# Normalising batch by batch beside the turning, and sampling points in float32, in a two-layer vision tower

### Which function is being tuned?

```python
q_feat = bilinear_sample(feature_map, ref)            # 8 x 1024 x 64
queries = q_feat @ W_q.T
h = gelu(layer_norm(q_feat @ W_o1 + b_o1, ln_g, ln_b))   # 16 wide
off = (h @ W_o2 + b_o2).reshape(B, Nq, NHEAD, 2) * OFFSET_SCALE
sampling_points = ref + off * scale                   # then the sampled attention
...
h = h + attn0(layernorm(h))
h = h + moe0(layernorm(h))     # router on layernorm(h), 8 experts
h = h + attn1(layernorm(h))    # one head
x = layernorm(h)
x = x + gqa(rmsnorm(x, ln1_w))
x = x + moe1(rmsnorm(x, ln2_w))
```

### Which lines change?

Three things are done. A class `Normal` takes the place of `normalise` in the two expert layers and in the second attention: it works on one batch at a time inside the block that doubles, turns and stores. The cast of K to bfloat16 goes from DVE to POOL. The sampling points drop the bfloat16 splits: features, hidden values and weights stay float32, two tiles are turned at once, and the output weights become block-diagonal, so one product serves eight tiles; patches have four buffers instead of two, and their first four loads are issued ahead of the weights.

```diff
+class Normal:
+        self.names = [] if rms else ["sum", "mean", "cen"]
+        self.after = ["ssq", "rstd", "out"] + ["weighted"] * (weight is not None) + ["one"] * one + ["biased"] * (bias is not None)
...
+    def root(self, act, b):
+        need(act, self.ready, 1)
+        need(act, self.ln, self.at(b, "ssq"))
+        self.nc.scalar.activation(self.of(self.std, b), self.of(self.ssq, b), ACT.Sqrt, bias=self.eps[:],
+                                  scale=1.0 / C).then_inc(self.rooted, 1)
...
+    def done(self, eng, b):
+        need(eng, self.ln, self.at(b, self.after[-1]))
...
 # normalised_channels (second attention); gates() has the same two loops
+        def _(dve):
+            dve.wait_ge(loaded, 16)
+            norm.centre(dve, 0)
+            for b in range(B):
+                if b + 1 < B:
+                    norm.centre(dve, b + 1)
+                norm.spread(dve, b)
+                norm.finish(dve, b)
...
+            norm.square(act, 0)
             for b in range(B):
                 if b + 1 < B:
-                    double(b + 1)
-                need(act, turned, b + 1)
-                nc.scalar.copy(K_all[:, at(b)], p_t[b % 2][:]).then_inc(kept, 1)
+                    norm.square(act, b + 1)
+                norm.root(act, b)
+                if b > 0:
+                    keep(b - 1)
+                need(act, turned, b - 1)
+                norm.done(act, b)
+                nc.scalar.copy(xt[b % 2][:], V_all[:, b * T:(b + 1) * T, :].unsqueeze(2).broadcast_to([P, T, 2, C])).then_inc(doubled, 1)
+            keep(B - 1)
...
 # sampling_points
+            sp.dma_start(f_ref[:], d["f_ref"]).then_inc(loaded, 16)
+            for b in range(NB):
+                fetch(b)
+            for r in range(2):
+                sp.dma_start(w_qo[r * C:(r + 1) * C], d["w_qo"]).then_inc(loaded, 16)
...
+            dve.wait_ge(loaded, 16 * NL)
...
-                    split(nc.vector, parts, NF * b + 2 + 1, x_p[0][:, :, 0:C], x_p[0][:, :, C:P],
-                          x_p[1][:, :, C:P], feat[:], rest[:])
-                    nc.vector.tensor_copy(x_p[1][:, :, 0:C], x_p[0][:, :, 0:C]).then_inc(parts, 1)
+                tt(half[:], x[:, :, 0:2], x[:, :, 2:4], ALU.add).then_inc(halved, 1)
+                need(dve, halved, b + 1)
+                need(dve, x_turned, b - 1)
+                tt(feat[b % 2][:], half[:, :, 0], half[:, :, 1], ALU.add).then_inc(summed, 1)
...
-            split(nc.vector, step, at["lin"], part(0), part(1), part(2), h[:], h_rest[:])
-            for k, src in ((3, 0), (4, 1), (5, 0)):
-                nc.vector.tensor_copy(part(k), part(src)).then_inc(step, 1)
...
+            for b in range(B):
+                mm = nc.tensor.transpose(p_h[b // (B // 2)][:, b % (B // 2)],
+                                         h[:, b * T:(b + 1) * T].rearrange("p t g -> p (t g)"), ident[:])
...
+                mm = nc.tensor.matmul(p_o[b // (B // 2)][:, b % (B // 2)], h_T[:, b], w_o2[:].rearrange("p t g -> p (t g)"),
+                                      start=True, stop=True)
```

More of the change, by code:

```diff
@@ L248, in _, with __init__, at, set_eps @@
                 beside(pool)
-def channel_major(nc, tag, ident, V_all, K_all, K_bf):
+class Normal:
+    def __init__(self, nc, m, x, out, rms=False, weight=None, bias=None, one=False):
+        self.nc, self.x, self.out, self.rms, self.weight, self.bias, self.one = nc, x, out, rms, weight, bias, one
+        self.sq = [m.sb(f"sq{u}", [P, T, C]) for u in range(2)]
+        self.mean, self.ssq, self.std = (m.sb(n, [P, NT]) for n in ("mean", "ssq", "std"))
+        self.eps = m.sb("eps", [P, 1])
+        self.ready, self.ln, self.squared, self.rooted = (m.sem(n) for n in ("eps_set", "ln", "squared", "rooted"))
+        self.names = [] if rms else ["sum", "mean", "cen"]
+        self.after = ["ssq", "rstd", "out"] + ["weighted"] * (weight is not None) + ["one"] * one + ["biased"] * (bias is not None)
+        self.order = [n for b in range(B) for n in
+                      ([(b, k) for k in self.names] if b < 1 else []) +
+                      ([(b + 1, k) for k in self.names] if b + 1 < B else []) + [(b, k) for k in self.after]]
+    def at(self, b, name):
+        return self.order.index((b, name)) + 1
+    def set_eps(self):
+        self.nc.gpsimd.memset(self.eps[:], EPS_RMS if self.rms else EPS).then_inc(self.ready, 1)
+    def of(self, v, b):
+        return v[:, b * T:(b + 1) * T]
+    def centre(self, dve, b):
+        if self.rms:
+            return
+        x, mean = self.of(self.x, b), self.of(self.mean, b)
+        self.nc.vector.tensor_reduce(mean, x, AX.X, ALU.add).then_inc(self.ln, 1)
+        need(dve, self.ln, self.at(b, "sum"))
+        self.nc.vector.tensor_scalar(mean, mean, 1.0 / C, None, ALU.mult).then_inc(self.ln, 1)
+        need(dve, self.ln, self.at(b, "mean"))
+        self.nc.vector.tensor_tensor(self.of(self.out, b), x, mean.unsqueeze(2).broadcast_to([P, T, C]),
+                                     ALU.subtract).then_inc(self.ln, 1)
+    def square(self, act, b):
+        if not self.rms:
+            need(act, self.ln, self.at(b, "cen"))
+        if b >= 2:
+            need(act, self.ln, self.at(b - 2, "ssq"))
+        self.nc.scalar.activation(self.sq[b % 2][:], self.of(self.x if self.rms else self.out, b),
+                                  ACT.Square).then_inc(self.squared, 1)
+    def spread(self, dve, b):
+        need(dve, self.squared, b + 1)
+        self.nc.vector.tensor_reduce(self.of(self.ssq, b), self.sq[b % 2][:], AX.X, ALU.add).then_inc(self.ln, 1)
+    def root(self, act, b):
[3 more added lines that the diff above has]
+                                  scale=1.0 / C).then_inc(self.rooted, 1)
+    def finish(self, dve, b):
+        tt = self.nc.vector.tensor_tensor
+        std, out = self.of(self.std, b), self.of(self.out, b)
+        need(dve, self.rooted, b + 1)
+        self.nc.vector.reciprocal(std, std).then_inc(self.ln, 1)
+        need(dve, self.ln, self.at(b, "rstd"))
+        tt(out, self.of(self.x, b) if self.rms else out, std.unsqueeze(2).broadcast_to([P, T, C]),
+           ALU.mult).then_inc(self.ln, 1)
+        if self.weight is not None:
+            need(dve, self.ln, self.at(b, "out"))
+            tt(out, out, self.weight[:].unsqueeze(1).broadcast_to([P, T, C]), ALU.mult).then_inc(self.ln, 1)
+        if self.one:
+            need(dve, self.ln, self.at(b, "out"))
+            self.nc.vector.memset(out[:, :, 0:1], 1.0).then_inc(self.ln, 1)
+        if self.bias is not None:
+            x = self.of(self.x, b)
+            tt(x, x, self.bias[:].unsqueeze(1).broadcast_to([P, T, C]), ALU.add).then_inc(self.ln, 1)
+    def done(self, eng, b):
+        need(eng, self.ln, self.at(b, self.after[-1]))
@@ L253, in channel_major, with normalised_channels @@
+def normalised_channels(nc, tag, ident, x, bias_row, V_all, K_all, K_bf):
     with ExitStack() as ctx:
         m = Scope(nc, ctx, tag + "n")
+        bias = m.sb("bias", [P, C])
         xt = [m.sb(f"xt{u}", [P, T, 2, C]) for u in range(2)]
         p_t = [m.ps(f"p_t{u}", [P, S]) for u in range(2)]
-        doubled, turned, kept, cast = (m.sem(n) for n in ("doubled", "turned", "kept", "cast"))
+        loaded, doubled, turned, kept, cast = (m.sem(n) for n in ("loaded", "doubled", "turned", "kept", "cast"))
+        norm = Normal(nc, m, x, V_all, bias=bias, one=True)
@@ L259, in channel_major, with _ @@
         block = m.block()
         at = lambda b: slice(b * S, (b + 1) * S)
+        @block.sync
+        def _(sp):
+            sp.dma_start(bias[:], bias_row.broadcast_to([P, C])).then_inc(loaded, 16)
+        @block.gpsimd
+        def _(pool):
+            norm.set_eps()
+            for b in range(B):
+                need(pool, kept, b + 1)
+                nc.gpsimd.tensor_copy(K_bf[:, at(b)], K_all[:, at(b)]).then_inc(cast, 1)
+            need(pool, cast, B)
+        @block.vector
+        def _(dve):
[6 more added lines that the diff above has]
+                norm.finish(dve, b)
+            norm.done(dve, B - 1)
@@ L262, in _, with keep @@
         @block.scalar
         def _(act):
[L264 to L269, removed]
+            def keep(b):
+                need(act, turned, b + 1)
+                nc.scalar.copy(K_all[:, at(b)], p_t[b % 2][:]).then_inc(kept, 1)
+            norm.square(act, 0)
             for b in range(B):
@@ L285, in _ @@
                 mm.then_inc(turned, 1)
[L287 to L292, removed]
 def attention(nc, tag, H, hid, ident, ident_bf, A_all, W_aug, V_all, Q_all, K_all, K_bf, A_row=None, masks=None):
@@ L1079, in _, with sampling_points @@
             taken_by_now(dve, "out", B - 1, 1)
-def sampling_points(nc, tag, d, ident_bf, Q_all, I_all, F_all):
+def sampling_points(nc, tag, d, ident, Q_all, I_all, F_all):
     G = 16
     N = C + G
+    NB = 4
+    HT = T // 2
     with ExitStack() as ctx:
         m = Scope(nc, ctx, tag + "s")
-        patch = [m.sb(f"patch{u}", [P, T, 4, C]) for u in range(2)]
```

(213 more changed lines are left out.)

17 lines of the change are left out of this document (5 added, 12 removed).

### Where does the old version spend its time?

One profiled execution on the slowest core, in us unless ns is written; L12 is line 12 of the kernel. 1 busy time (PEld: TensorE's weight loads), 2 busy tenths in 40 slices (PEclk: granted clock), 3 DMA queues, 4 the chain that ended last, 5 costly groups with the idle time before them and its releaser, 6 DMA issues. The chain is left out here.

```text
span 2961.0 us, 37263 instructions
## 1 busy us (share of the span) xinstructions
PE 2445.5 (83%) x13417; PEld 950.0 (32%) x13462; DVE 2197.5 (74%) x3293; ACT 1351.5 (46%) x2203; POOL 654.8 (22%) x726
## 2 busy tenths in 40 slices
PE   3233899999999999999999649589569988659997
PEld 3221333333333333333333243222123333323332
DVE  7587899999999999999866434556676765257776
ACT  3212455555555555555555434444325545523332
POOL 1176433334333333331000020000212221100000
PEclk8555999999999999999999859789779999779998
DMA  3033111111111111110000000000000000000001
GB/s 115 26 103 94 56 46 49 53 44 54 48 46 56 44 51 51 44 52 21 1 1 1 1 5 1 1 1 1 1 4 2 1 1 1 1 18 1 1 1 29
DMA packets 50498, 83.43 MB, mean 28 GB/s; under 512 B 23240, under 2 KB 33480, under 8 KB 50320
## 3 DMA queue, kind: packets, MB, share of 16 engines
q0 software_dynamic: 24576, 67.14, 7.8%
q1 hardware_dynamic: 25744, 13.96, 1.8%
HBM read 78.24 MB, written 2.10 MB: 27 GB/s over the span
## 5 line engine op out<-in xcount | busy, mean ns | idle before, releaser
L1658 ACT ACTIVATE l0a_ex<-l0a_p_s 128x512 f32<-128x512 f32 x1024 | 555.9, 594 | 595.6 <-PE l0a_p_s L1522 592.3
L1819 DVE TENSOR_REDUCE l0a_down<-l0a_p_m 128x1 f32<-128x1024 f32 x512 | 625.2, 1221 | 138.8 <-PE l0a_p_m L1505 138.2
L1445 POOL DMA_INDIRECT tkd_patch<-pixels,tk_I_all x512 | 507.8, 992 | 714.8 <-DVE tkd_half L1729 573.0
L1534 PE MATMUL l0a_p_z<-l0a_ex,l0a_V_two 128*64 128x512 f32 x2048 | 553.7, 619 | 0.2 <-ACT l0a_ex L1658 0.2
L1522 PE MATMUL l0a_p_s<-l0a_q_full,l0a_K_two 64*128 64x512 f32 x2048 | 527.1, 593 | 10.2 <-ACT l0a_ex L1658 10.2
L994 DVE TENSOR_REDUCE q1a_part<-q1a_p_r 128x4 f32<-128x512 f32 x288 | 180.5, 685 | 87.4 <-remote 22.5
L1505 PE MATMUL l0a_p_m<-l0a_K_bf,l0a_q_bf 64*128 64x512 bf16 x1024 | 202.9, 393 | 25.8 <-DVE l0a_down L1819 25.8
L1522 PEld LDWEIGHTS l0a_p_s<-l0a_q_full,l0a_K_two 64*128 64x128 f32 x2048 | 198.4, 191 | 35.9 <-ACT l0a_ex L1658 20.8
L934 ACT ACTIVATE q1a_ex<-q1a_p_s 128x1024 f32<-128x1024 f32 (+1 forms) x192 | 145.5, 808 | 136.2 <-PE q1a_p_s L873 135.2
L2192 PE MATMUL m1e_p_a<-m_X_all,m1e_w_in 64*128 64x512 f32 x352 | 179.8, 624 | 17.9 <-DVE m1e_spread L2293 17.0
L1505 PEld LDWEIGHTS l0a_p_m<-l0a_K_bf,l0a_q_bf 64*128 64x128 bf16 x1024 | 49.5, 93 | 437.8 <-issue 239.8
(11 more groups left out here) (415 smaller groups left out, 3403.0 us busy)
## 6 DMA issues: line engine op xcount, KB each, us to landing
tks_patch<-patches SPq DMA_DIRECT2D x8, 1024.0 KB, 5.6
tkd_patch<-pixels,tk_I_all POOLq DMA_INDIRECT x512
l0a_q_full<-l0a_shift SPq DMA_DIRECT2D x128, 4.0 KB
out_tokens<-g_hid SPq DMA_DIRECT2D x1, 2048.0 KB, 11.1
m1e_w_in<-w SPq DMA_DIRECT2D x2, 340.0 KB
q1a_Q_all<-q1a_shift SPq DMA_DIRECT2D x32, 4.0 KB
m1e_w<-w SPq DMA_DIRECT2D x1, 320.0 KB
l1a_q_full<-l1a_shift SPq DMA_DIRECT2D x16, 4.0 KB
```

What stands on the lines that cost most here:

```text
L1445: nc.gpsimd.indirect_dma_start(out=patch[r][:, n, :], out_offset=None, in_=d["pixels"], in_offset=bass.IndirectOffsetOnAxis(ap=I_all[:, ta ...
L1534: nc.tensor.matmul(p_z[e * C:(e + 1) * C, :], V_two[:, b % 2, t, :], ex[:, (2 * u + e) % RE, :], start=(t == 0), stop=(t == T - 1)).then_i ...
L1658: nc.scalar.activation(ex[:, c % RE], p_s[c % 3][:], ACT.Exp).then_inc(exp_done, 1)
L1819: reduce(down[i % 2][:, t:t + 1], p_m[:], AX.X, ALU.max, negate=True).then_inc(m_taken, 1)
```

### How long did it take before?

| what | value |
|---|---|
| time, median of 3 runs (lowest to highest) | 2975.27 us (2962.8 to 2976.27) |
| the profiled execution: its own time, its span | 2962.83 us, 2961.0 us |
| busy: PE, DVE, ACT, POOL | 83%, 74%, 46%, 22% of the span |
| sampling points | 3.7 us (first transfer issued) to about 129 us |
| first expert layer, first instruction of the normalisation to the first on the router's logits | 1687.4 to 1740.1, 52.7 us |
| second attention, normalisation to the last cast of K | 1890.0 to 1931.6, 41.6 us |
| second expert layer, first instruction to the first on the logits | 2549.6 to 2588.7, 39.1 us |
| doubling one batch (ACT, 128x1024), storing one turned batch (ACT) | 1.05 us, 1.01 us |
| one 128x128 f32 transpose: first expert layer; the other two stages (medians) | 421 ns; 273 ns |
| DVE on 128x512 f32: add, multiply or reduce | 0.69 us each |

### What did the forecast say?

The prediction took DVE to bound the sampling points and ACT's order to chain the normalisations. Sampling points -30 us and normalisations +1 gave about -29 on 2975, so 2946 us, range 2926 to 2965.

### Did it help?

Change in run time: -1.1%.

The changed kernel takes 2935.48 us (median of 4 runs, 2933.16 to 2939.63) against 2973.96 us of the kernel before (4 runs, 2962.8 to 2976.27): a ratio of 0.9886, 95% interval 0.987 to 0.9903. The prediction was 2946 us, between 2926 and 2965. The profiled execution of after took 2935.41 us with a span of 2932.4 us, that of before a span of 2961.0 us: 28.6 us less.

| stretch | before | after | change |
|---|---|---|---|
| start to DVE's first work on gathered pixels | 152.94 us | 120.97 us | -32.0 |
| first expert layer, first instruction to the first on the logits | 52.7 us | 47.4 us | -5.3 |
| second attention, first instruction to the first of the next block | 42.7 us | 46.7 us | +4.0 |
| second expert layer, first instruction to the first on the logits | 39.1 us | 43.9 us | +4.8 |

What follows compares the result with a forecast made beforehand.

Steps and rivals of the forecast that it cites:

- A batch of the sampling points: Sampling-point loop: without splits a batch costs VectorE about 4.3 us instead of 6.85, so eight save 20 us.
- The weights behind four patches: Start of the sampling points: loop begins 2 us later, since the weights queue behind four patches of 1 MB.
- The tail of 7.6 us: Sampling points, after the loop's last batch: the 7.6 us tail becomes 2 us shorter.
- From the gelu to the scaled offsets: End of the sampling points: 17.9 us become about 8 with eight float32 transposes and eight products, so 10 go.
- these four terms, forecast as -30: Sampling points together: batches, later start, tail and gelu-to-offsets passage give -30 us, as the next stage waits for this block.
- a chain on ScalarE: Three normalisations: double, turn on PE, store, double next; 4.3 us a batch, or 5.5 with transposes of 0.421 us.
- 4.3 forecast for it: Second attention: VectorE needs about 3.5 us a batch in the normalisations, 4.3 with the bias.
- that case: PE at half clock in the three normalisation stages: about 10 us more each than about 42, 45 and 41 us.
- the +25 us: Three normalisations with PE at half clock in all: +25 us in all, against -5 at the full clock.
- the middle that I took, +1: Three normalisations: a mixture of clocks, as PE now pauses in every batch, between -5 and +25 us: +1.
- The forecast sum, -29: Whole kernel: sampling points -30 and normalisations +1, about -29 us on 2975.

### Why was the prediction right?

The main cause of the measured outcome is that the sampling points no longer split their values into bfloat16 parts. With the new sampling points alone the kernel took 2938.76 us against 2969.55 (ratio 0.9904); with the new normalisations alone 2969.03 (ratio 1.0003). In the traces the sampling points save 32.0 us and the normalisations cost 3.5, in all 28.6 us less. Of the 32.0, 21.3 are VectorE's work in the loop over eight batches and 12.6 the passage from the gelu to the scaled offsets; 3.7 are lost at the start. The float32 form, the pairing of tiles and the block-diagonal weights came together and were not run apart.

- A batch of the sampling points was forecast to fall from 6.85 to 4.3 us: it fell to 4.19. VectorE worked without a pause in both kernels, so the five split instructions came off the path in full. The two further patch buffers had little part in it: with two buffers instead of four a batch took 4.5 us, far from 6.85.
- The weights behind four patches were forecast to cost 2 us: they cost 3.7 (first batch at 20.87 instead of 17.18 us). With two patches ahead of them it started at 14.50. The loads did not travel more slowly: SyncE issued the last of them 6.2 us later.
- The tail of 7.6 us behind the last batch was forecast 2 us shorter; it is 7.1. The last batch was turned and copied by 56.25 us, but its product began only at 58.62, behind the product of the batch before (2.0 us) and ScalarE's copies of that. The forecast had put both beneath VectorE's work, where they lie in the loop, but not at its end.
- From the gelu to the scaled offsets 8 us were forecast instead of 17.9: it takes 5.3 (75.30 to 80.61). Of the 12.6 us saved, 5.0 are VectorE's split of the hidden values (93.50 to 98.45 us in the kernel before); the rest is the turning and multiplying on TensorE, which went in small steps from 98.56 to 110.82 us and now takes two passes, 75.35 to 79.85. The sum of these four terms, forecast as -30, measured -30.8.
- In the normalisations a chain on ScalarE was forecast, double a batch, turn it on TensorE, store it, double the next, and it is there: 4.02 us a batch in both expert layers, and 3.67 in the first once the order of the two copies was swapped. In the second attention VectorE sets 4.34, against 4.3 forecast for it. The step that failed is the size of the chain, and with it the price of the clock. I had taken eight transposes of 0.421 us as one after another, 3.4 us at the half clock. They overlap: eight take 1.97 us at a granted clock of 0.50, so the half clock makes a chain of 4.0 us, not 5.5. (The terms as written add up to 4.2 and 5.4 us; 4.3 and 5.5 were rounded up.) The same reading made the 8 us of the point above too long.
- All three stages ran at the half clock and took 47, 47 and 44 us, where that case had been put at 52, 55 and 51. So the +25 us for it was far too high; the middle that I took, +1, came close to the measured +3.5 by luck, for the mixture of clocks that it stood for did not occur.
- Not forecast: 5.4 us of the first expert layer in which a tiny VectorE instruction stood behind GpSimd's clearing of the gate tile. With the clearing put behind the last normalised batch it took 0.17 us instead of 5.53, but the kernel was no faster (2940.16 us in one run), for GpSimd's next instruction then held up VectorE.
- The forecast sum, -29, is what the traces show (-28.6); the medians differ by 38.5. The execution of before that was profiled was its fastest of four; in 13 further runs the same code took 2952 to 2976 us, and against their median, 2969.55 us, the changed kernel is 34.1 us faster. One source of that spread is shown: the kernel before turns a batch for its experts in 1.85 or 3.71 us with the granted clock, and in two traces of the same code its first expert layer differed by 11.4 us and its second by 7.7, the other way. In the profiles of the changed kernel and of the new normalisations alone those two layers ran at 0.50 throughout and agree within half a microsecond. The +3.5 us therefore hold against the one trace of before. Where the rest of the 10 us lies stays open.

### What carries over to other kernels?

Look first for the engine that never pauses in a loop: taking instructions from it pays in full (2.66 us a batch here), while overlapping stages pays only if no engine's order chains them again. Splitting long instructions into eight short ones has its own price: in the first expert layer VectorE normalised all tokens in 18.6 us with long instructions, and needs 3.5 us a batch, 28 us for eight, with short ones, 0.43 of each 3.5 spent waiting for ScalarE's root. Before crediting an overlap, check the granted clock of the stage in more than one trace of the same code.

### What did the runs show of the hardware?

- A VectorE instruction can stand still for as long as one of GpSimd runs. A scaling of 128x8 elements took 5.53 us beside a memset and 0.17 without it; a subtraction of two inputs took 6.59 us instead of 0.69 beside GpSimd's addition. Reductions were not held: a sum over 128x512 elements, started at 1656.28 us during the memset, took 0.68 us, and a maximum over as many, during the addition, 0.69. The Trainium skill, "SBUF — State Buffer", section "Who interferes with whom", says that copies and tensor_scalar in a two-port mode and GpSimd's instructions block each other for a whole instruction, that a VectorE instruction with two SBUF inputs contends with a GpSimd instruction that reads SBUF but not with one that only writes it, and that reductions never contend. These traces agree: the scaling ended with the memset (1662.53 and 1662.51 us), the two-input subtraction just behind the addition (1705.48 and 1704.93), and a two-input subtraction started at 1655.67 us, during the memset, took its 0.69 us. That the scaling ran in a two-port mode no row shows.
- The mean duration of a matmul record is not its rate: transposes of 421 ns each came eight in 1.97 us.
- TensorE stayed at the lower clock level (0.50) in the changed kernel between 1680 and 1700 us, though busy for 19.05 of the 20. In all five traces with the new normalisations the transposes of the three stages took 417 to 422 ns (medians), the length at that level. The turning of the kernel before, entered in the first expert layer after a pause of 28 to 29 us each time, stayed at 0.50 in one trace and reached the full clock in that of the new sampling points alone. What decides between the two was not settled.
- Small loads issued behind 4 MB of patches on the same queue landed 6.4 us later than behind 2 MB, while the transfers moved about 350 GB/s. The delay lies ahead of their issue: SyncE took 5.98 us to issue four patches and 1.04 for two, one issue alone 3.45 us, and from issue to landing the last weights took 3.1 and 3.3 us (medians).
